# The last two weight slabs worked off by token tiles, with the output staging in the finished tiles

## The edit

The last 16 groups are put in the order of a table: the two last slabs alternate by tiles, the older slab three groups ahead. All eight pieces of these two slabs lie in memory together: seven in the ring and the last, g = 63, in a buffer over the router's weights, loaded after piece 48. `attn_T` and `ln2T` are laid out tile by tile, so that a tile whose last group is done leaves 8 KB per partition in one piece; two quarters of its output are staged there, and the other two in the tile before. The residual buffers move to where `xb` was, and their loads no longer wait for group 120. A tile's final part follows its group of the last slab.

```diff
+LAST = [(6, 0), (6, 1), (6, 2), (7, 0), (6, 3), (7, 1), (6, 4), (7, 2), (6, 5), (7, 3), (6, 6), (7, 4), (6, 7), (7, 5), (7, 6), (7, 7)]
+
+def place(n):
+    if n < 112:
+        return n // 8, n % 8
+    return 8 + LAST[n - 112][0], LAST[n - 112][1]
...
-    attn_T = sb("attn_T", (128, H, TOWN), BF16, RA)
-    ln2T = sb("ln2T", (128, KT, TOWN), BF16, RA)
+    attn_T = sb("attn_T", (128, NT, H, 128), BF16, RA)
+    ln2T = sb("ln2T", (128, NT, KT, 128), BF16, RA)
...
-    ostage = [sb(f"ostage_{i}", (128, 1024), F32, RING + 8192 + 4096 * i) for i in range(4)]
-    zst = [sb(f"zst_{i}", (128, 1024), BF16, RING + 8192 + 16384 + 2048 * i) for i in range(4)]
+    ostage = [sb(f"ostage_{i}", (128, 1024), F32, RA + 4096 * i) for i in range(2 * NT)]
...
+    zst = [sb(f"zst_{i}", (128, 1024), BF16, M1 + 15072 + 2048 * i) for i in range(4)]
+    piece_x = sb("piece_x", (128, 8, OC), BF16, M1 + 2272)
...
+        def stage(t, k):
+            if k < 2:
+                return ostage[2 * t + k]
+            return ostage[2 * max(t - 1, 0) + k - 2]
...
-                    sync.dma_start_transpose(out=attn_T[:, h, :].rearrange("p (b r) -> p b r", b=NT), in_=bl[h & 1][:, :, :].rearrange("p b d -> p (b d)")).then_inc(s_at[h & 1], 16)
+                    sync.dma_start_transpose(out=attn_T[:, :, h, :], in_=bl[h & 1][:, :, :].rearrange("p b d -> p (b d)")).then_inc(s_at[h & 1], 16)
...
-                        sync.dma_start(out=out_hbm[t * 128:(t + 1) * 128, 1024 * k:1024 * k + 1024], in_=ostage[k][:, :]).then_inc(s_os[k], 16)
+                        sync.dma_start(out=out_hbm[t * 128:(t + 1) * 128, 1024 * k:1024 * k + 1024], in_=stage(t, k)[:, :]).then_inc(s_os[t][k], 16)
...
-                for g in range(64):
+                for g in range(63):
...
+                    if g == 48:
+                        gpsimd.wait_ge(s_r, NT)
+                        gpsimd.dma_start(out=piece_x[:, :, :], in_=base_l[7, 3]).then_inc(s_wx, 16)
...
-                gpsimd.wait_ge(s_g, 120)
...
                 def group_matmul(n, k):
-                    s, t = n // 8, n % 8
+                    s, t = place(n)
                     g = 4 * s + k // 8
+                    weights = piece_x if g == 63 else piece[g % 7]
...
-                    mm = tensor.matmul(GB[n % 4][:, :], src[:, k, t * 128:(t + 1) * 128], piece[g % 7][:, k % 8, :], start=(k == 0), stop=(n < 64 and k == KT - 1))
+                    mm = tensor.matmul(GB[n % 4][:, :], src[:, t, k, :], weights[:, k % 8, :], start=(k == 0), stop=(n < 64 and k == KT - 1))
...
-                for t in range(NT):
-                    fin_stats(t)
-                    for k in range(4):
-                        vector.wait_ge(s_zl[k], 16 * (t + 1))
-                        vector.wait_ge(s_fo, 4 * t + k + 1)
-                        vector.tensor_add(ostage[k][:, :], ostage[k][:, :], zst[k][:, :]).then_inc(s_add, 1)
+                for n in range(112, 128):
+                    s, t = place(n)
+                    group_stats(n)
+                    if s == 15:
+                        fin_stats(t, n)
+                        for k in range(4):
+                            vector.wait_ge(s_zl[k], 16 * (t + 1))
+                            vector.wait_ge(s_fo, 4 * t + k + 1)
+                            vector.tensor_add(stage(t, k)[:, :], stage(t, k)[:, :], zst[k][:, :]).then_inc(s_add, 1)
...
-                        if t >= 1:
-                            scalar.wait_ge(s_os[k], 16 * t)
-                        scalar.activation(out=ostage[k][:, :], in_=proj[:, t, 1024 * k:1024 * k + 1024], func=AF.Identity, scale=rs[p][:, :], bias=cfin[p][:, :]).then_inc(s_fo, 1)
+                        if k >= 2 and t < 2:
+                            scalar.wait_ge(s_os[0][k - 2 if t == 0 else k], 16)
+                        elif k >= 2:
+                            scalar.wait_ge(s_os[t - 1][k - 2], 16)
+                        scalar.activation(out=stage(t, k)[:, :], in_=proj[:, t, 1024 * k:1024 * k + 1024], func=AF.Identity, scale=rs[p][:, :], bias=cfin[p][:, :]).then_inc(s_fo, 1)
+
+                for n in range(112, 128):
+                    s, t = place(n)
+                    evict(n)
+                    if s == 15:
+                        finish(t)
```

More of the change, by code:

```diff
@@ L212, in build_program @@
         s_zl = [sem(f"s_zl{i}") for i in range(4)]
-        s_os = [sem(f"s_os{i}") for i in range(4)]
+        s_os = [[sem(f"s_os{t}_{k}") for k in range(4)] for t in range(NT)]
+        s_wx = sem("s_wx")
         def ln1T_tile(k0, k1, i):
@@ L271, in _ @@
                         sync.wait_ge(s_add, 4 * t + k + 1)
-                        sync.dma_start(out=out_hbm[t * 128:(t + 1) * 128, 1024 * k:1024 * k + 1024], in_=ostage[k][:, :]).then_inc(s_os[k], 16)
-                for k in range(4):
-                    sync.wait_ge(s_os[k], 16 * NT)
+                        sync.dma_start(out=out_hbm[t * 128:(t + 1) * 128, 1024 * k:1024 * k + 1024], in_=stage(t, k)[:, :]).then_inc(s_os[t][k], 16)
+                for t in range(NT):
+                    for k in range(4):
+                        sync.wait_ge(s_os[t][k], 16)
             @block.gpsimd
@@ L403, in group_matmul @@
                 def group_matmul(n, k):
-                    s, t = n // 8, n % 8
+                    s, t = place(n)
                     g = 4 * s + k // 8
+                    weights = piece_x if g == 63 else piece[g % 7]
                     if t == 0 and k % 8 == 0:
-                        tensor.wait_ge(s_w[g % 7], slot_uses(g))
+                        if g == 63:
+                            tensor.wait_ge(s_wx, 16)
+                        else:
+                            tensor.wait_ge(s_w[g % 7], slot_uses(g))
                     if k == 0 and n >= 4:
@@ L417, in rider @@
                 def rider(n):
-                    s, t = n // 8 - 8, n % 8
+                    s, t = place(n)
+                    s -= 8
                     if t == 0:
@@ L489, in router @@
                     for k in range(KT):
-                        mm = tensor.matmul(ps[4 + (t & 1)][:, 0:136], ln2T[:, k, t * 128:(t + 1) * 128], ar_s[:, k, :], start=(k == 0), stop=(k == KT - 1))
+                        mm = tensor.matmul(ps[4 + (t & 1)][:, 0:136], ln2T[:, t, k, :], ar_s[:, k, :], start=(k == 0), stop=(k == KT - 1))
                     mm.then_inc(s_r, 1)
@@ L610, in group_stats @@
                 def group_stats(n):
-                    s, t = (n // 8) % 8, n % 8
+                    s, t = place(n)
+                    s %= 8
                     vector.wait_ge(s_ev, n + 1)
@@ L698, in _, with fin_stats @@
                     gate_b(t)
-                for n in range(64, 120):
+                for n in range(64, 112):
                     group_stats(n)
-                def fin_stats(t):
+                def fin_stats(t, n):
                     p = t & 1
-                    group_stats(120 + t)
-                    vector.wait_ge(s_st, 121 + t)
+                    vector.wait_ge(s_st, n + 1)
                     vector.bn_aggr(mv[p][:, :], bnp[:, t, :, :]).then_inc(s_fmv, 1)
@@ L819, in ln2_evict @@
                     scalar.wait_ge(s_lp, G + 1)
-                    scalar.activation(out=ln2T[:, 8 * g:8 * g + 8, t * 128:(t + 1) * 128], in_=psT[2 + (G & 1)][:, :], func=AF.Copy).then_inc(s_lpe, 1)
+                    scalar.activation(out=ln2T[:, t, 8 * g:8 * g + 8, :], in_=psT[2 + (G & 1)][:, :], func=AF.Copy).then_inc(s_lpe, 1)
                 def gate_scale(t):
@@ L891, in _ @@
                 evict_base(7)
-                for n in range(72, 120):
+                for n in range(72, 112):
                     if n == 96:
@@ L895, in _, with finish @@
                     evict(n)
-                for t in range(NT):
+                def finish(t):
                     p = t & 1
-                    evict(120 + t)
                     if t == 0:
```

## What the kernel has to compute

```python
def _L0_attn_ref(x, Wq, Wk, Wv, Wo):
    Q = (x @ Wq.T).reshape(B, S, H, DH).transpose(0, 2, 1, 3)
    K = x @ Wk.T
    V = x @ Wv.T
    Qr = Q * cos + _rotate_half(Q) * sin
    Kr = K * cos + _rotate_half(K) * sin
    out = _sliding_window_attn(Qr, Kr, V, SCALE, WINDOW)   # sigmoid scores, normalised, blended windows
    out = out.transpose(0, 2, 1, 3).reshape(B, S, HD)
    return out @ Wo.T

def _L0_ffn_ref(x, base_W, router_W, lora_A, lora_B):
    base = jnp.einsum('bsd,od->bso', x, base_W)
    probs = softmax(jnp.einsum('bsd,ed->bse', x, router_W))
    top_vals, top_idx = jax.lax.top_k(probs, TOP_K)
    ...
    mid = jnp.einsum('bsd,edr->bser', x, lora_A) * w_dense[..., None]
    inc = jnp.einsum('bser,erd->bsd', mid, lora_B)
    return base + inc * SCALING

x = x + _layernorm(_L0_attn_ref(_layernorm(x), Wq, Wk, Wv, Wo))
x = x + _layernorm(_L0_ffn_ref(_layernorm(x), base_W, router_W, lora_A, lora_B))
```

## Where the time went without the edit

| what | value |
|---|---|
| time, median of 3 runs | 1760.99 us (1758.07 to 1761.1) |
| the profiled execution's own time | 1757.67 us |
| its span, slowest core (core 3) | 1756.1 us (cores: 1740.8 to 1756.1) |
| granted TensorE clock, mean of each core | 0.979 to 0.982 |
| busy: TensorE, VectorE, ScalarE | 93%, 40%, 36% |
| chain that ended last: TensorE, DMA, ScalarE | 81%, 12%, 3% |
| `piece<-base_l` loads | 1024 KB each, 15.2 us from issue to landing |

### Profiler output for the unedited kernel

One profiled execution on the slowest core, in us unless ns is written; L12 is line 12 of the kernel. 1 busy time (PEld: TensorE's weight loads), 2 busy tenths in 40 slices (PEclk: granted clock), 3 DMA queues, 4 the chain that ended last, 5 costly groups with the idle time before them and its releaser, 6 DMA issues.

```text
span 1756.1 us, 28089 instructions; the slowest of 8 cores (1740.8 to 1756.1 us)
## 1 busy us (share of the span) xinstructions
PE 1634.1 (93%) x9824; PEld 868.9 (49%) x9824; DVE 695.6 (40%) x1960; ACT 638.6 (36%) x1063; POOL 79.9 (5%) x155
## 2 busy tenths in 40 slices
PE   2799999999999999999999999998999999999990
PEld 1555565666666566544444444444654444444440
DVE  3465467666677666730010001037721000000244
ACT  3766455555555555520000000039510000000244
POOL 0000000000000000000000000000000000000011
PEclk9899999999999999999999999998999999999995
DMA  9975376666654433465435542587543553255299
GB/s 250 260 226 110 57 103 100 92 98 99 85 91 72 76 65 63 71 103 83 77 58 96 96 66 52 99 174 224 134 70 57 99 99 56 50 93 99 62 266 271
DMA packets 67688, 193.28 MB, mean 110 GB/s; under 512 B 38240, under 2 KB 40800, under 8 KB 51808
## 3 DMA queue, kind: packets, MB, share of 16 engines
q0 software_dynamic: 18784, 121.74, 41.5%
q1 hardware_dynamic: 47328, 68.44, 14.0%
q10 hardware_dynamic: 1440, 1.31, 0.3%
HBM read 271.26 MB, written 33.55 MB: 174 GB/s over the span
## 4 chain that ended last, share of the span: by engine, by line
PE 81%; DMA 12%; ACT 3%; issue 2%; DVE 1%; ACTq 0%; POOL 0%; DVEq 0%; SPq 0%; POOLq 0%
PE ps_all L411 40%; PE ps_all L352 25%; PE ps_all L399 5%; PE ps_all L383 5%; DMA piece<-wo_l 4%; DMA out<-ostage 3%; PE ps_all L363 3%; DMA wkv<-wkv_l 2%; DMA piece<-base_l 1%; ACT ostage L912 1%; PE ps_all L490 1%; PE ps_all L473 1%; DMA xb<-xb_scratch 1%; ACT ln1T L755 1%; PE ps_all L421 1%
## 5 line engine op out<-in xcount | busy, mean ns | idle before, releaser
L352 PE MATMUL ps_all<-ln1T,wq 128*128 128x512 bf16 x2048 | 504.6, 380 | 0.0
L411 PE MATMUL ps_all<-piece,attn_T 128*128 128x512 bf16 x2048 | 449.9, 381 | 9.1 <-DVE rt L566 4.3
L411 PE MATMUL ps_all<-piece,ln2T 128*128 128x512 bf16 x2048 | 454.4, 379 | 0.6 <-DMA piece<-base_l 0.5
L613 DVE BATCH_NORM_STATS2 bnp<-proj 128x6 f32<-128x512 bf16 x128 | 87.8, 692 | 669.7 <-ACT proj L796 669.7
L768 ACT ACTIVATE sig<-ps_all,kb 128x512 bf16<-128x512 f32 x384 | 263.1, 687 | 243.8 <-PE ps_all L383 242.8
L411 PEld LDWEIGHTS ps_all<-piece,attn_T 128*128 128x128 bf16 x2048 | 200.3, 98 | 252.2 <-issue 17.9
L796 ACT ACTIVATE proj<-ps_all 128x512 bf16<-128x512 f32 x128 | 75.9, 596 | 680.0 <-PE ps_all L411 352.1
L411 PEld LDWEIGHTS ps_all<-piece,ln2T 128*128 128x128 bf16 x2048 | 199.2, 98 | 240.0 <-issue 3.3
L352 PEld LDWEIGHTS ps_all<-ln1T,wq 128*128 128x128 bf16 x2048 | 200.2, 98 | 162.6 <-issue 1.1
L383 PE MATMUL ps_all<-qT,krT 128*128 128x256 bf16 x768 | 144.7, 273 | 2.0 <-ACT sig L768 2.0
L399 PEld LDWEIGHTS ps_all<-v_sb,sig 128*128 128x128 bf16 x1536 | 100.3, 98 | 31.2 <-issue 2.2
(11 more groups left out here) (86 smaller groups left out, 788.3 us busy)
## 6 DMA issues: line engine op xcount, KB each, us to landing
wq<-wq_l POOLq DMA_DIRECT2D x32, 1024.0 KB, 10.5
piece<-wo_l POOLq DMA_DIRECT2D x32, 1024.0 KB, 15.5
piece<-base_l POOLq DMA_DIRECT2D x32, 1024.0 KB, 15.2
xst<-x_ext SPq DMA_DIRECT2D x24, 1024.0 KB, 16.0
out<-ostage SPq DMA_DIRECT2D x32, 512.0 KB, 7.9
xb_scratch<-x_ext POOLq DMA_DIRECT2D x8, 1024.0 KB, 18.3
xb<-xb_scratch SPq DMA_DIRECT2D x16, 512.0 KB, 7.1
z_scratch<-proj SPq DMA_DIRECT2D x16, 512.0 KB, 7.7
```

Of the source, the lines that this page charges most:

```text
L352: mm = tensor.matmul(ps[6 + (U & 1)][:, :], wq[h & 3][:, k, :], ln1T[:, k, 512 * half:512 * half + 512], start=(k == 0), stop=(k == KT - 1))
L411: mm = tensor.matmul(GB[n % 4][:, :], src[:, k, t * 128:(t + 1) * 128], piece[g % 7][:, k % 8, :], start=(k == 0), stop=(n < 64 and k == K ...
L613: vector.bn_stats(bnp[:, t, s, :], proj[:, t, s * OC:(s + 1) * OC]).then_inc(s_st, 1)
```

## A guess before measuring

The prediction took the output transfers behind TensorE's end to bound the kernel: a 47.2 us tail falling to 22 us saves 25 us, 1761 - 25 = 1736 us, range 1728 to 1746.

## On the chip

The edit saved 1.4% of the run time.

| | before | after |
|---|---|---|
| time, median of 4 runs | 1759.92 us (1758.07 to 1761.1) | 1734.54 us (1733.63 to 1735.48) |
| ratio to before | | 0.9857, 95% interval 0.984 to 0.9874 |
| span, slowest core | 1756.1 us (core 3) | 1732.2 us (core 0) |
| end of TensorE, slowest core | 1708.9 us | 1711.7 us |
| from there to the end, slowest core | 47.2 us | 20.5 us |

The tail of a core is its span less the end of its last matmul, both from the trace; means are taken over the eight cores because the end of TensorE differs by over 10 us from core to core in every run. The change made the kernel 25.4 us (1.43%) faster.

What follows compares the result with a forecast made beforehand.

Steps and rivals of the forecast that it cites:

- The end is set by transfers behind TensorE: Output stage before: 47.2 us without matmul after TensorE's end, a transfer-bound tail; 25.2 MB, 97 us at 260 GB/s.
- The first tile comes 36 us earlier, then one in 14.2 us, longer than its transfers need: Last two slabs alternated: first tile complete 36 us earlier, then one per 14.2 us, against 12 us for its 3.15 MB.
- TensorE's end stays: End of matmuls, before about 1708.9 us: weights, riders and evictions should arrive in time, so it does not move.
- The way to a slower end that was named: Transposing DMA, writing eight separated blocks a head, or late evictions hold TensorE up over 29 us: 1765 us; slower 0.04.
- Sixteen staging buffers take the store wait away: Output staging: sixteen buffers in the dead activations remove the wait for stores; no size of its own given.
- 8.4 MB left, 21 to 24 us, and a serial chain of 18 us or more: Tail: 8.4 MB from 8 us before TensorE's end take 29 to 32 us; chain is 6 us plus 12.2 us.
- the 22 us taken: Tail behind TensorE's end after the change: 22 us taken, from 21 to 24 by bytes and 18 or more by chain.
- 25 us saved: Whole kernel: tail falls from 47.2 to 22 us, so 25 us off 1761 us.

## Afterwards

### Why the prediction was right

The forecast was 1736 us (1728 to 1746) and faster; the time is 1734.54 us against 1759.92, ratio 0.9857 (0.984 to 0.9874). The main cause: in the order by tiles the first tile is complete 35.6 us earlier, so that of the 25.2 MB of stores and residual reloads 6.7 MB instead of 12.0 pass behind TensorE's last matmul and the rest under matmuls. The tail behind that matmul fell from 45.3 to 22.8 us (these are means of eight cores). With the order alone put back, and everything else of the change kept, the kernel took 1755.88 us, ratio 1.001 (0.9968 to 1.0053) to before, with a tail of 44.7 us: without the order there is no gain. With the new order and only four staging buffers the ratio was 0.9859 and the tail 23.6 us: the gain does not need the sixteen buffers. The earlier residual loads were in all runs and were not taken out of the new order.

- "The end is set by transfers behind TensorE": right. With the old order and only the bytes of the stores halved, 8.4 MB less, the tail fell from 44.7 to 28.5 us with no engine's work changed; with all bytes the DMA engines were 0.96 to 0.99 busy at 274 to 305 GB/s from 26 us before TensorE's end on. In the tail after, on the slowest core, they moved 322 GB/s at a share of 0.95. The Trainium skill, "DMA: Bandwidth & Descriptors", section "Bandwidth", gives about 358 GB/s as a core's share of HBM when both cores of a pair stream. The traces agree in that no stretch of 13 us or more used here lies above it, and with the old order put back and the DMA engines 0.98 busy for the 45 us behind TensorE, 300 GB/s was moved; for 2.4 us at a time 410 GB/s is reached there.
- "The first tile comes 36 us earlier, then one in 14.2 us, longer than its transfers need": right. The first tile's normalisation constant was begun 82.5 us before TensorE's end instead of 46.9, on every core. The DMA share was 0.63 between 1660 and 1680 us and 0.94 between 1680 and 1700, and on the slowest core no engine waited for a store or a residual from 1641 us to TensorE's end: the transfers kept up with the tiles.
- "TensorE's end stays": right. The mean over the cores is 1703.4 us after 1704.3; the slowest core's is 2.8 us later, 1711.7 after 1708.9, which is why the slowest span fell by 23.9 us although its tail lost 26.7. The way to a slower end that was named, a transposing DMA held up by its separated output blocks, did not come: its median landing was 5.0 us after 4.9.
- "Sixteen staging buffers take the store wait away": nearly true of the wait (6.2 us were left of 22.4, all in the first tile, which has only two buffers), and worth next to nothing in time. With the new order and four buffers the ratio was 0.9859 (0.9757 to 0.996) and the tail 0.8 us longer. With sixteen buffers and the old order ScalarE's wait for stores fell from 22.4 to 8.2 us and the time stayed, though there the first tile's own wait cost some 6 us at the start, so that a small worth of the buffers may be hidden. The prediction set this beside the order without a term of its own, and its sum did not need one.
- "8.4 MB left, 21 to 24 us, and a serial chain of 18 us or more": 20.5 us on the slowest core, 22.8 in the mean, so the 22 us taken fit, in part by luck, for both halves were off and in opposite ways. The bytes: 322 GB/s were moved behind TensorE's end, above the 260 to 289 reckoned with, and at that rate 8.4 MB begun 8 us before it would be through 18 us behind it. The chain: VectorE's last work on tile 6 ended 8.1 us behind TensorE (6 was said), 3.7 us of waits for residuals included, and 12.4 us of tile 7's statistics, normalisation, additions and last store followed (12.2 was read from the trace before), 20.5 us in all. The two limits lie close together and hold each other up: with half of each store left out, 3.1 MB less in those three tiles, the tail lost 6.9 us in the mean, not the 11 to 12 that the bytes alone would give, and 15.9 us stayed.
- "25 us saved": 25.4 us were measured, and this too is closer than its terms: on the slowest core of the profiled executions the tail lost 26.7 us, and TensorE's later end gave 2.8 us of it back.

What stays open: how much of the remaining 22.8 us an earlier reload of the last two residuals, or a shorter chain, would take; neither was tried.

### What to carry to other kernels

When the last product is followed by work on each finished row tile, count from when the tiles become complete: finishing them through the last two weight slabs, spaced by more than a tile's transfers, moved the output under the matmuls and was worth 25 us here, while twelve staging buffers more changed the tail by less than 1 us in the new order and gave no gain that shows in the old one. A wait for a buffer is only worth removing if what holds the buffer is not itself the limit: with the old order and the DMA engines 0.96 to 0.99 busy, 12.5 us less of waiting for stores came back as 10.2 us more of waiting for residuals (means of eight cores). Check a byte count against the serial chain of the last two tiles too; here the two lay within 3 us of each other, so that relieving one alone (half of the store bytes) gave 6.9 us and not the 11 to 12 that its own count said.

### What had not been expected

In the old order the serial chain of VectorE and ScalarE was a second limit close behind the transfers: 8.6 us a tile, which is longer than the 7.12 us in which TensorE delivers one. With half of the store bytes gone a tail of 28.5 us was left, some of it still waits for stores and residuals; without any wait, eight tiles at that pace would leave 22 to 24 us (an estimate from that run's trace). So faster transfers alone could have brought the old order to about the 22.8 us of the new one, and further only with a shorter chain. The ends of TensorE also differ by 10 us and more between the cores of one run (1696.4 to 1711.7 us after), which is as much as two thirds of the tail; without the tails of all cores the slowest span would have mixed the two.
